# Half the keys dropped while sorting, the clamped source as one weighed row, node lists from the first gather

## The diff under test

- The sort: blocks of 128 keys are sorted (28 exchanges of 4096 columns), then each pair of blocks keeps its lower 64 + 64 keys and everything after runs on 2048 columns. Merges are mirrored, so a step is two instructions and not four. A flag (`left_out`) is raised when a key that counts was dropped.
- The lists: each node's keys with a source below 8,191 are taken from the row pair that was gathered first, aligned by shifts there; at most 23 (`CAP`). They are stored to DRAM beside the node's table row, with the number of its clamped edges, and come back with `own_rows` (48 floats a row for 24). The second gather (`got`) and the compaction (`slots`) are gone. A node listed twice has two slots.
- The clamped source: row 8,191 is loaded once for all partitions and enters every node's sum with its count as weight, ahead of the batches.
- Nodes that don't fit (over 23, or the flag) take overflow rounds over the raw edge list; 32 edges or more is no longer the bound.

```diff
-SLOT_CUTS = (0, 2, 3, 4, 5, 6, 7, 8, 9, 10, 12, 14, 20, SLOTS)
+CAP = 23
+LISTED = ROW + CAP + 1
+SLOT_CUTS = (0, 2, 3, 4, 5, 6, 7, 8, 9, 10, 12, 14, 18, CAP)
...
-    phases = [("row", [(b, k) for k in range(1, ROWBITS) for b in range(k - 1, -1, -1)], None)]
+    climb = lambda k: [(k - 1, True)] + [(b, False) for b in range(k - 2, -1, -1)]
+    phases = [("wide", [e for k in range(1, BLOCK_BITS + 1) for e in climb(k)], None)]
+    phases.append(("cut", [(KEPT_BITS, True)], None))
+    phases.append(("row", climb(KEPT_BITS + 1)[1:] + [e for k in range(KEPT_BITS + 2, ROWBITS) for e in climb(k)], None))
...
-        for j in range(1 if step is None else 2 if step[1] is None else 4):
+        for j in range(1 if step is None else 2):
...
-INDEX = [("fields", 1.6)] + [(f"hot_{q}", 3.5) for q in range(P // FIRST_COLS)] + [("counts", 1.5), ("first_rows", 0.7)] \
-    + [(f"{n}_{h}", us) for h in range(HALVES) for n, us in INDEX_RUNS + INDEX_RANKS] + [(f"{n}_{h}", us) for h in range(HALVES) for n, us in INDEX_SLOTS] + [("rounds", 1.3)]
+INDEX = [("fields", 1.4)] + [(f"hot_{q}", 3.5) for q in range(FIRST_KEYS // FIRST_COLS)] + [("counts", 1.7), ("first_rows", 0.9)] \
+    + [(f"{n}_{h}", us) for h in range(HALVES) for n, us in INDEX_NODES + INDEX_RANKS] + [(f"rounds_{h}", 1.0) for h in range(HALVES)]
...
+            def lists(h):
+                sp.wait_ge(lists_ready, h + 1)
+                sp.dma_start(env.table_dram[h * HALF * P:(h + 1) * HALF * P, ROW:LISTED].rearrange("(t p) f -> p t f", p=P), env.lists[:, h * HALF:(h + 1) * HALF, :]).then_inc(lists_out[h], 16)
...
-                    for t in range(k * KEYS_AT_ONCE, (k + 1) * KEYS_AT_ONCE):
-                        key_gather(env.key_rows[:, t, :], env.key_row_index[:, t:t + 1], got_keys[half])
...
+                for j in range(u.first, u.last):
+                    v.tensor_tensor((dv[:, :, 0, :], other(dv))[j], sv[:, :, 0, :], other(sv), (ALU.min, ALU.max)[j]).then_inc(sort_step, 1)
...
-    link(v.tensor_tensor(w, w, times.unsqueeze(3).to_broadcast(by_slot), ALU.mult))
...
+            link(v.tensor_tensor(last_w[:, :, :], last_w[:, :, :], times.to_broadcast(all_heads), ALU.mult))
+            link(v.tensor_tensor(DEN[:, :, :], own_w[:, :, :], last_w[:, :, :], ALU.add))
...
+            link(v.tensor_tensor(by_head(last_acc[:, :, :]), last_rows, last_w[:, :, :].unsqueeze(3).to_broadcast(by_expert), ALU.mult))
+            link(v.tensor_tensor(ACC[:, :, :], ACC[:, :, :], last_acc[:, :, :], ALU.add))
```

More of the change, by code:

```diff
@@ L36 @@
 SLOTS = 1 << SLOT_BITS
-KEY_ROWS = E_TOTAL // SLOTS
+RAW_ROWS = E_TOTAL // SLOTS
+PER_IN = E_TOTAL // P
+BLOCK_BITS = 7
+KEPT_BITS = BLOCK_BITS - 1
+PER = PER_IN >> (BLOCK_BITS - KEPT_BITS)
+KEY_ROWS = P * PER // SLOTS
 HALVES = 2
@@ L100, in __init__ @@
         self.room, self.at = room, at
-        places = AT_TILES * SLOTS
-        self.rows = [self.take([AT_TILES, SLOTS, ROW]) for u in range(2)]
+        places = AT_TILES * CAP
+        self.rows = [self.take([AT_TILES, CAP, ROW]) for u in range(2)]
         self.logits, self.weights = self.take([places + AT_TILES, HEADS]), self.take([places + AT_TILES, HEADS])
-        self.penalty = self.take([AT_TILES, SLOTS])
+        self.penalty = self.take([AT_TILES, CAP])
         self.batch_max, self.new_max, self.batch_den = (self.take([AT_TILES, HEADS]) for n in range(3))
@@ L206, in of_tile @@
                                 with eng.Fori(0, ROUNDS_IN) as ri:
-                                    r = ro * ROUNDS_IN + ri + 2
-                                    with eng.If(n > r):
-                                        more(t, r, before + r)
+                                    with eng.If(n > ro * ROUNDS_IN + ri + 2):
+                                        more(t)
             for half in range(HALVES):
@@ L213, in further_rounds @@
                 of_tile(last)
-                below = eng.value_load(env.tile_rounds[0:1, last - 1:last], min_val=0, max_val=E_TOTAL // SLOTS)
+                below = eng.value_load(env.tile_rounds[0:1, last - 1:last], min_val=0, max_val=RAW_ROWS + 1)
                 with eng.If(below > 1):
@@ L217, in further_rounds, with answer @@
                         of_tile(t_in + half * HALF)
+        def answer(eng, sem):
+            eng.wait_ge(sem, 1)
+            eng.sem_clear(sem)
         @block.gpsimd
@@ L222, in _, with more @@
             pool.wait_ge(turn, 1)
-            pool.wait_ge(counted, 1)
             pool.wait_ge(cleared, 2)
[L226 to L233, removed]
+            def more(t):
+                answer(pool, of_index)
+                for k in range(2):
+                    pool.indirect_dma_start(out=of_keys[:, k, :], out_offset=None, in_=env.raw_edges,
+                                            in_offset=bass.IndirectOffsetOnAxis(ap=of_row[:, k:k + 1].bitcast(U32), axis=0),
+                                            bounds_check=2 * RAW_ROWS - 1, oob_is_err=False).then_inc(of_dma, 16)
+                pool.wait_ge(of_dma, 32)
                 pool.dma_reset(range(of_dma.num, of_dma.num + 1))
@@ L236, in more @@
                 pool.sem_inc(of_keys_in, 1)
[L237 to L250, removed]
+                answer(pool, of_slots)
+                for j in range(SLOTS):
+                    gather_rows(pool, env, of_g[:, j, :], of_slot[:, j:j + 1].bitcast(U32), of_got)
+                pool.wait_ge(of_got, 16 * SLOTS)
                 pool.dma_reset(range(of_got.num, of_got.num + 1))
@@ L290, in link @@
                 dve.wait_ge(step, count[0])
[L292 to L298, removed]
@@ L299, in _ @@
-            dve.sem_inc(counted, 1)
             v.memset(R.rows[1], 0.0).then_inc(cleared, 1)
             v.memset(of_g[:, :, :], 0.0).then_inc(cleared, 1)
[L302 to L306, removed]
+            own, all_heads = env.own_rows, [P, NT, HEADS]
@@ new lines, in _ @@
+            times = own[:, :, LISTED - 1:LISTED]
+            link(v.tensor_tensor(own_e[:, :, :], own[:, :, 16:20], own[:, :, 20:ROW], ALU.add))
+            link(v.scalar_tensor_tensor(own_e[:, :, :], own_e[:, :, :], SLOPE, own_e[:, :, :], ALU.mult, ALU.max))
+            dve.wait_ge(last_in, 16)
+            link(v.tensor_tensor(last_e[:, :, :], own[:, :, 20:ROW], last_row[:, 16:20].unsqueeze(1).to_broadcast(all_heads), ALU.add))
+            link(v.scalar_tensor_tensor(last_e[:, :, :], last_e[:, :, :], SLOPE, last_e[:, :, :], ALU.mult, ALU.max))
@@ L321, in first @@
             def first(t):
[L323 to L329, removed]
@@ L330, in first @@
-                dve.sem_clear(of_step)
-            def more(t, r, c):
-                link = Chain(dve, of_step, 0, FURTHER_STEPS)
[L335 to L344, removed]
-                link(v.scalar_tensor_tensor(of_slot[:, :], of_pen[:, :], float(NODES), of_slot[:, :], ALU.mult, ALU.add))
+                v.memset(of_row[:, 0:1], -1)
@@ new lines, in first, with more @@
+                v.memset(of_row[:, 1:2], RAW_ROWS - 1).then_inc(of_step, 1)
+                answer(dve, of_step)
+            def more(t):
+                link = Chain(dve, of_step, 0, FURTHER_STEPS)
+                v.tensor_scalar(of_row[:, :], of_row[:, :], 1.0, None, ALU.add).then_inc(of_index, 1)
+                answer(dve, of_keys_in)
+                link(v.tensor_tensor(of_pen[:, :], of_keys[:, 1, :], env.spilled_id[:, bass.ds(t, 1)].to_broadcast([P, SLOTS]), ALU.not_equal))
+                link(v.tensor_scalar(of_slot[:, :], of_keys[:, 0, :], float(NODES - 1), float(ROW_STEP), ALU.min, ALU.mult))
+                link(v.scalar_tensor_tensor(of_slot[:, :], of_pen[:, :], float(NODES * ROW_STEP), of_slot[:, :], ALU.mult, ALU.add))
@@ L442 @@
 PARTS = 2
+NEAR = 2
+FIRST_KEYS = PER // SLOTS
 FIRST_COLS = 16
@@ L465, in sort_plan @@
         phases.append(("to_column", None, None))
-        phases.append(("column", [(b - ROWBITS, None) for b in range(k - 1, ROWBITS - 1, -1)] + [(b, None) for b in range(ROWBITS - 1, 6, -1)], None))
+        phases.append(("column", [(b - ROWBITS, False) for b in range(k - 1, ROWBITS - 1, -1)] + [(b, False) for b in range(ROWBITS - 1, 6, -1)], None))
         phases.append(("to_row", None, None))
-        phases.append(("row", [(b, None) for b in range(6, -1, -1)], None))
+        phases.append(("row", [(b, False) for b in range(6, -1, -1)], None))
     steps, cur = [], 0
@@ L478, in sort_plan @@
     inside = lambda step: step[1] is None or (1 << step[1][0]) * 2 * PARTS <= PER
-    apart = lambda n: turns[0] - 2 <= n and steps[n][0] not in turning and inside(steps[n])
+    near = lambda n: any(abs(n - turn) <= NEAR for turn in turns)
+    apart = lambda n: near(n) and steps[n][0] not in turning and inside(steps[n])
     units, fills, last_of = [], [], {}
@@ L498, in sort_plan @@
         if not apart(n):
-            unit(n, 0, whole, due(PARTS - 1))
+            unit(n, 0, slice(0, PER_IN if kind == "wide" else PER), due(PARTS - 1))
             last_of.update({(n, k): len(units) - 1 for k in range(PARTS)})
```

(80 more changed lines are left out.)

376 lines of the change are left out of this document (137 added, 239 removed).

## What the kernel has to compute

```python
edge_index = jax.random.randint(ks[6], (2, N_EDGES), 0, B * N, jnp.int32)   # B * N = 32768
...
h = (x_flat @ W_gat).reshape(M, HEADS, NUM_EXPERTS)                          # M = 8192
src = jnp.concatenate([edge_index[0], loops])
dst = jnp.concatenate([edge_index[1], loops])
e = jax.nn.leaky_relu(a_src[src] + a_dst[dst], negative_slope=0.2)
e_max = jax.ops.segment_max(e, dst, num_segments=M)
ee = jnp.exp(e - e_max[dst])
denom = jax.ops.segment_sum(ee, dst, num_segments=M)
msg = h[src] * (ee / (denom[dst] + 1e-16))[:, :, None]
agg = jax.ops.segment_sum(msg, dst, num_segments=M).reshape(M, HEADS * NUM_EXPERTS) + b_gat
```

## Baseline

| what | value |
|---|---|
| median of three runs | 3757.55 us (3756.03 to 3761.73) |
| span of the profiled execution | 3757.3 us |
| TensorE busy | 2573.4 us, 68% |
| VectorE busy | 2557.6 us, 68% |
| ScalarE busy | 1332.3 us, 35% |
| GpSimd busy | 1521.1 us, 40% |

### Its profile

How to read it: one execution, slowest core, us unless ns; L and a number is a source line. 1 busy time by engine, 2 the same in 40 slices (tenths; PEclk the granted TensorE clock), 3 DMA queues, 4 the chain that set the end, 5 groups by cost and what they waited for, 6 DMA issues and landing times. The chain is left out here.

```text
span 3757.3 us, 44096 instructions
## 1 busy us (share of the span) xinstructions
PE 2573.4 (68%) x13000; PEld 1854.9 (49%) x13000; DVE 2557.6 (68%) x5518; ACT 1332.3 (35%) x2934; POOL 1521.1 (40%) x1359
## 2 busy tenths in 40 slices
PE   5689898898888888972000034274987888988881
PEld 2355555555545545531000023264876887878781
DVE  5888998899998885776554467756777525575312
ACT  3344444455445544421000011132333545534440
POOL 0010011000000004876377556774172357667476
PEclk9789998899888988886555556587988998989895
DMA  2000000000000005111100021261443566767683
GB/s 103 3 21 22 23 21 15 12 21 18 21 21 21 21 18 71 34 40 20 56 8 8 4 66 40 44 161 34 130 133 80 136 183 180 189 161 194 168 215 95
DMA packets 314167, 264.08 MB, mean 70 GB/s; under 512 B 102347, under 2 KB 247735, under 8 KB 313384
## 3 DMA queue, kind: packets, MB, share of 16 engines
q1 hardware_dynamic: 274824, 212.78, 20.0%
q0 software_dynamic: 39072, 48.21, 6.6%
HBM read 201.31 MB, written 60.82 MB: 70 GB/s over the span
## 5 line engine op out<-in xcount | busy, mean ns | idle before, releaser
L830 POOL TENSOR_TENSOR a_rstd<-a_var,minus_half 128x4 f32<-128x4 f32 x64 | 126.1, 1971 | 1295.2 <-DVE a_var L1364 1287.9
L1458 DVE TENSOR_TENSOR room<-room 128x1024 f32<-128x1024 f32 (+1 forms) x460 | 589.2, 1306 | 20.6 <-ACT room L1230 8.3
L73 POOL DMA_INDIRECT got_room<-table_dram,slot_row x426 | 449.3, 1055 | 173.6 <-issue 173.6
L2027 POOL DMA_INDIRECT c_slots<-sent,c_tokens_of_slots x340 | 350.4, 1031 | 289.6 <-PE bank L2190 204.2
L423 PE MATMUL bank<-ident,room 128*128 128x128 f32 x192 | 36.1, 332 | 595.4 <-DMA room<-in_adj 449.5
L2073 PE MATMUL bank<-c_expert_w,weights_f 128*128 128x128 f32 x2720 | 348.9, 285 | 15.1 <-DVE c_made L2441 11.2
L2261 ACT ACTIVATE weights_f<-bank,c_expert_b 128x256 f32<-128x256 f32 x680 | 278.4, 471 | 217.6 <-PE bank L2073 217.2
L2073 PEld LDWEIGHTS bank<-c_expert_w,weights_f 128*128 128x128 f32 x2720 | 342.2, 202 | 24.3 <-issue 10.2
L2073 PE MATMUL bank<-c_slots_t,c_expert_w 128*128 128x256 f32 x1360 | 344.0, 399 | 3.9 <-ACT weights_f L2261 2.0
L423 PEld LDWEIGHTS bank<-ident,room 128*128 128x128 f32 x192 | 28.3, 173 | 601.6 <-DMA room<-in_adj 450.7
L1462 DVE TENSOR_TENSOR room<-room 128x1024 f32<-128x1024 f32 x264 | 316.0, 1234 | 5.0
(11 more groups left out here) (525 smaller groups left out, 5415.0 us busy)
## 6 DMA issues: line engine op xcount, KB each, us to landing
c_expert_w<-in_weights_c SPq DMA_DIRECT2D x340, 256.0 KB
made<-c_made SPq DMA_DIRECT2D x170, 128.0 KB
results_dram<-a_results SPq DMA_DIRECT2D x64, 256.0 KB, 2.1
room<-results_dram SPq DMA_DIRECT2D x16, 1024.0 KB, 7.7
c_expert_b<-in_f_b SPq DMA_DIRECT2D x170, 64.0 KB
room<-in_adj SPq DMA_DIRECT2D x32, 256.0 KB, 5.6
sent<-c_rows_to_send SPq DMA_DIRECT2D x32, 256.0 KB, 2.3
got_room<-table_dram,slot_row POOLq DMA_INDIRECT x426, 2.5
```

The lines of the kernel that those rows point to most:

```text
L73: pool.indirect_dma_start(out=dst, out_offset=None, in_=env.table_dram, in_offset=bass.IndirectOffsetOnAxis(ap=index, axis=0), bounds_chec ...
L830: rstd.did(g_.tensor_tensor(st.rstd[:, :], st.var[:, :], env.minus_half[:, 0:GT], ALU.pow), what, k)
L1458: ins = v.tensor_tensor(dv[:, :, j, :], sv[:, :, 0, :], sv[:, :, 1, :], (ALU.min, ALU.max)[j])
L2027: pool.indirect_dma_start(out=XS[p.r % S_BUFS][:, j, :], out_offset=None, in_=env.sent_dram[p.q], in_offset=bass.IndirectOffsetOnAxis(ap=T ...
```

## Measured

The kernel now needs 5.4% less time.

The changed kernel took 3555.82 us (median; 3553.58 to 3558.41) against 3757.14 before: ratio 0.946, interval 0.9446 to 0.9473, 201 us less. Its profiled execution spans 3554.3 us.

A forecast was written before the change was run, and what follows sets the result against it. The prediction took TensorE and its handoffs to bound the first stage, and second-half gathers to be on the chain ending last. Gains of 100 + 40 + 48 + 60 + 40 - 10 = 278 us gave 3,480 us, range 3,390 to 3,560.

The forecast's parts named there:

- 140 us were counted: First stage: about 100 us from TensorE's halved transposes and VectorE answering sooner, plus 40 from index work after the sort.
- TensorE and its handoffs bound this stage: Stretch of 1500 to 1600 us, after the sort: TensorE reaches 91 us of 100, VectorE 73, so TensorE bounds.
- the 100 us counted for TensorE's side: First stage: half the sort's transposes go and VectorE answers sooner, together about 100 us less.
- the 40 for the index work: First stage's drain: index work no longer follows the sort there; second key-row gather and compaction go, 40 us less.
- 414 us less of VectorE, not expected back in time: Sort's exchanges: VectorE's 905 us fall to an estimated 491, 414 less, which was not expected back in time.
- The 4096-wide exchanges ahead of TensorE's handoffs: First stage: exchanges twice as long precede TensorE's handoffs and stored lists delay own-row gathers; about 3,790 us, slower 0.04.
- 48 us for the first half's 32 saved gathers: Attention's first half: without the clamped source's gathered slot, 32 gathers at 1.49 us each go, 48 us less.
- 60 for the overflow rounds: Attention: two overflow rounds, with 28 us of waiting at the key gather alone, go; about 60 us together.
- less 10 for the new prologue: The last-row prologue, new with the change, adds about 10 us.
- 40 for the third stage: Attention's second half: its 32 saved gathers are on the chain that ended last, so 40 of 48 us count.

## Afterwards

### Why the prediction was right in its range and too high in every gain

The prediction gave 3,480 us in a range of 3,390 to 3,560, and 278 us of gain. Measured were 3555.8 us and 201 us: faster, as forecast, 4 us inside the far end of the range. No gain made up for another; each came out smaller than it was counted. The gain's largest part lies in the first stage, for which 140 us were counted and which ended 92.2 us sooner (VectorE's first instruction of the attention block at 1690.2 us for 1782.4). Its main cause: the long index work behind the sort no longer holds the stage's end, and the layers' own chain through TensorE ends 72.6 us sooner. The other parts are two overflow rounds and 64 gathers that GpSimd no longer does.

- **"TensorE and its handoffs bound this stage": the step that failed for the kernel before.** There the sort ended at 1415.1 us, and behind it three series of 64 or 65 gathers on GpSimd (336 us with their gaps and waits) filled most of the 367 us up to the attention. When the pacing of the old kernel's planner was switched off (it lets units of the sort catch up in a run, ahead of the layer's steps), TensorE finished 46 us sooner and the attention began no sooner (1788.4 us). So a TensorE that was done sooner gave nothing by itself. But TensorE was close behind: the last group's table rows were stored at 1708.3 us, and by the 54.5 us that the changed kernel takes from there to the attention it could have begun at 1763 (an estimate). So shorter index work alone would have given the kernel before some 20 us, by the same estimate. In the changed kernel the layers do bind: GpSimd waits for the last group's table rows, stored at 1635.7 us, 72.6 sooner. Thus the 100 us counted for TensorE's side came to some 73, and the 40 for the index work to some 20.
- **What made TensorE's side shorter: half the transposes, the likely cause, and hardly a freer VectorE.** With pacing off in both kernels, and the changed one's exchanges done at full width, the last table rows were stored at 1661.3 and 1611.7 us, 49.5 apart. Between these two lie half the sort's transposes (37.4 us of TensorE for 74.3 with pacing on), mirrored exchanges and shorter index work, which were not measured one by one. Exchanges at half width gave 6.6 more (1605.1), and pacing holds back the changed kernel by 30.6 us, for 47.1 in the one before: 49.5 + 6.6 + 47.1 - 30.6 = 72.6.
- **"414 us less of VectorE, not expected back in time": right, with the short index work.** Exchanges fell from 905 to 498.5 us, for the estimated 491. With pacing off, running them at full width after the cut cost 356 us more of VectorE and only 15.3 us of the stage (1674.9 for 1659.6), 17.9 us of the whole. With the old index work behind it the sort did hold the stage's end; what the halved exchanges would have given there was not run.
- **The 4096-wide exchanges ahead of TensorE's handoffs: named as the way to be slower, and it came true in part.** The planner counts sort units, and set 13 of them in a row at 75 us (29.5 us); TensorE stood 19.0 us for one addition behind them, and the second group's table rows were stored at 282.9 us for 252.6. With that catching up switched off the changed kernel took 3525.7 us, 33 under what it takes on that chip, and its attention began 30.6 us sooner. The kernel before has such a run too (20 exchanges in 26.6 us, TensorE standing 16.2), which held back TensorE there but not the stage's end. From before to after the start of the attention moves by +6.0 (pacing off), -113.5 (the changed kernel without pacing, its exchanges at full width), -15.3 (at half width) and +30.6 (pacing on again), together -92.2.
- **48 us for the first half's 32 saved gathers: 43.3.** With one more slot gathered for every pair of tiles (426 gathers for 362) the first half's batches took 274.1 us for 234.0, so 40 are the gathers' own, and the whole kernel took 57 us more.
- **60 for the overflow rounds, less 10 for the new prologue: 40.5.** The rounds alone, left out of the kernel before, gave 33 us between the block's start and the first batch's exponentials (35.2 for 68.4), 36 us of the whole; they were over-sized, since part of their time was a start-up of GpSimd that stays (21.9 us without them). The prologue that weighs the clamped row cost nothing that shows: GpSimd's first gather is 19.4 us into the block, and the first batch waited for it.
- **40 for the third stage: 27.0.** 18.7 return with that added slot. The rest is open. Of the two rows that the 40 were read from, only the first (`got_room L73`, 3%) is these gathers; `got_room L2042` (1%) gathers expert results from `made` into the same buffer.

On VectorE half the columns take more than half the time: exchanges of 2048, 1024 and 512 output columns took 2,291, 1,223 and 689 ns on average.

The Trainium skill, VectorE: DVE Perf Modes, section "The TRN2 errata", gives (N+151)/0.96 ns for an fp32 `tensor_tensor` add, 2,291 at 2048 and 691 at 512. The trace agrees for these minima and maxima, with 2,291 and 689 ns.

### What to carry to other kernels

When two engines are both nearly full, neither has to be what sets the end: follow the last thing that the next stage waits for back to its source, here gathers on an engine that is 40% busy over the whole. Then ask what stands close behind it, here TensorE's last group, 20 us behind: that bounds what either cut can give alone. A planner that paces work by the count of its pieces changes its order when pieces change length; after such a change look for runs of one kind in the engine's timeline. An experiment that gives the expected number is no proof until its trace shows the expected wait: with the exchanges at full width after the cut the kernel lost 71 us as expected, but by another cause, a run of 53 exchanges at the start behind which TensorE stood 109.6 us.

### What the runs showed of the hardware

An exchange that reads and writes one operand in reverse order along the row is no slower: the 56 exchanges of 2048 output columns in the changed kernel, a quarter of them mirrored, take 2,291 ns on average; 36 of that width in the kernel before, none mirrored, take 2,290. A gather of 128 rows by an index costs GpSimd some 1.0 to 1.3 us on average and mostly 0.30 us before the next, with no order by the row's length: 1,041 ns for 96 bytes (the source rows), 1,069 for 192 (own rows and lists, in the run at full width without pacing), 1,116 for 256 (the first key rows there), but 1,237 for 96 bytes (own rows in the kernel before) and 1,303 for 256 (its second key rows). Their count shows in the time: 64 more of them took the changed kernel 57 us. At the start of the attention block some 20 us pass on GpSimd before the first gather in which the profile shows neither work nor a wait (18.4 us after its clearing instruction in the changed kernel, 21.9 in the kernel before without overflow rounds).
